# The first group's queues reordered, and phi's noise added by accumulating transfers

### Which function is being tuned?

```python
Q = layernorm(x) @ Wq + bq; K = ctx @ Wk + bk; V = ctx @ Wv + bv
scores = where(key_mask, Q @ K.T / sqrt(512), -1e9)
x = x + softmax(scores) @ V @ Wo + bo
h = layernorm(x)
real = h @ cos(theta + theta_noise)     # 512 x 512 each
imag = h @ sin(phi + phi_noise)
out = x + sqrt(real * real + imag * imag)
```

### What does the change do?

Phi's noise is no longer loaded into a tile and added by GpSimd. GpSimd issues two DMA transfers that add it, from DRAM, onto the loaded phi. The second half of theta's sum goes from GpSimd to VectorE. ScalarE centres two of the four chunks of Wq. The scale of vw is made from the root of the sum of its squares (squares with a running sum on ScalarE, one matmul with ones, a power on GpSimd) in place of its largest magnitude (a reduction, a transpose, a second reduction, a matmul, a reciprocal). The softmax subtracts the maximum and sums within the exponential, one instruction for each tile. The queues of the first group get another order on every engine: all four transposes are issued before the loads of the group after next, the first product no longer waits for the second batch's values, and its wait on the cosines is per half.

```diff
 (SP)
-                sp.dma_start(angle_n[part][:, cols_], n_dram[:, cols_]).then_inc(ld_angle[part][half], 16)
+                if part == 0:
+                    sp.dma_start(angle_n[part][:, cols_], n_dram[:, cols_]).then_inc(ld_angle[part][half], 16)
...
-            transpose_h(0, [0, 1, 2])
+            transpose_h(0, [0, 1, 2, 3])
             sp.wait_ge(scores_mm, 2)
             load_xT(0, 1)
             sp.wait_ge(x2_made, TILES)
             load_x(0, 1)
-            transpose_h(0, [3])
 (POOL)
+            def add_noise(half):
+                pool.wait_ge(ld_angle[1][half], 16)
+                cols_ = slice(HALF * half, HALF * half + HALF)
+                pool.dma_start(angle_w[1][:, cols_], phi_noise[:, cols_], accum_op=ALU.add).then_inc(phi_summed[half], 16)
...
             rstd_of_x(0)
             sum_angle(0, 0)
-            sum_angle(0, 1)
+            add_noise(0)
+            add_noise(1)
             rstd_first(0)
             rstd_first(1)
-            sum_angle(1, 0)
             rstd_first(2)
-            sum_angle(1, 1)
             rstd_first(3)
+            pool.wait_ge(vw_norm_read, 1)
+            nc.gpsimd.tensor_tensor(vw_norm_inv[:, :], vw_norm[:, :], minus_half[:, 0:1], ALU.pow).then_inc(vw_norm_inverted, 1)
 (PE)
+                    if first and k % 2 == 0:
+                        pe.wait_ge(w_ready, 2 * part + k // 2 + 1)
...
+            feed_first(0, 0)
             pe.wait_ge(vw_ready, 2)
-            pe.wait_ge(w_ready, 2)
-            feed_first(0, 0)
             feed_first(1, 0)
-            pe.wait_ge(key_max_made, 1)
-            nc.tensor.transpose(pT_bank[0:1, 0:KEYS], key_max[:, :], ident[0:KEYS, 0:KEYS]).then_inc(key_max_mm, 1)
+            pe.wait_ge(key_norm_made, 1)
+            nc.tensor.matmul(pT_bank[:, 0:1], ones_keys[:, :], key_norm[:, :], start=True, stop=True).then_inc(vw_norm_mm, 1)
             feed_first(2, 0)
-            pe.wait_ge(vw_max_made, 1)
-            nc.tensor.matmul(pT_bank[:, P:P + 1], ones_row[:, :], vw_max[:, :], start=True, stop=True).then_inc(vw_max_mm, 1)
             feed_first(3, 0)
             scores(2, 0)
-            pe.wait_ge(w_ready, 4)
             feed_first(0, 1)
             pe.wait_ge(vw_stacked, 3 * 16)
             attend(1, 1, 0)
+            attend(1, 1, 1)
             feed_first(1, 1)
-            attend(1, 1, 1)
+            attend(1, 1, 2)
             feed_first(2, 1)
-            attend(1, 1, 2)
+            attend(1, 1, 3)
             feed_first(3, 1)
-            attend(1, 1, 3)
 (ACT)
-                nc.scalar.activation(probs[:, :, :], shifted[:, :, :], ACT.Exp).then_inc(probs_made, 1)
+                for j in range(TILES):
+                    last = nc.scalar.activation(probs[:, j, :], logits[:, j, :], ACT.Exp, bias=minus_top[:, j:j + 1],
+                                                accum_out=total[:, j:j + 1])
+                last.then_inc(probs_made, 1)
...
+            act.wait_ge(pT_mm, 1)
+            nc.scalar.activation(probsT[:, :], pT_bank[0:KEYS, :], ACT.Copy).then_inc(pT_copied, 1)
             act.wait_ge(half_pi_made, 1)
             sine(0, 0)
-            act.wait_ge(pT_mm, 1)
-            nc.scalar.activation(probsT[:, :], pT_bank[0:KEYS, :], ACT.Copy).then_inc(pT_copied, 1)
             sine(0, 1)
             high_first(0)
             high_first(1)
+            act.wait_ge(vw_ready, 2)
+            nc.scalar.activation(vw_squares[:, :, :], vw[:, :, :], ACT.Square, accum_out=key_norm[:, :]).then_inc(key_norm_made, 1)
+            high_first(2)
             turns_of(1, 0)
-            high_first(2)
+            high_first(3)
             turns_of(1, 1)
-            high_first(3)
             sine(1, 0)
             square_first(0, 0)
+            sine(1, 1)
             square_first(1, 0)
-            sine(1, 1)
 (DVE)
             softmax_shift(0, 0)
+            sum_angle(0, 1)
             reduce_angle(0, 0)
             reduce_angle(0, 1)
             softmax_total(0)
             dve.wait_ge(ld_bo, 16)
             values_ready(0)
-            low_half_of_sine(0, 0)
             residual(0, 0, 0)
             stats_ready(0, 0)
             mean_of_x2(0, 0)
+            low_half_of_sine(0, 0)
...
             normal_first(1)
+            values_ready(1)
             residual(0, 0, 2)
...
             low_half(0, 1)
-            values_ready(1)
...
             low_half(0, 2)
-            reduce_angle(1, 0)
             normal_first(3)
-            dve.wait_ge(vw_ready, 2)
-            nc.vector.tensor_reduce(key_max[:, :], vw[:, :, :].rearrange("p b d -> p (b d)"), AX.X,
-                                    ALU.max, apply_absolute_value=True).then_inc(key_max_made, 1)
+            stats_of_x(1, 0)
             low_half(0, 3)
-            reduce_angle(1, 1)
-            stats_of_x(1, 0)
             dve.wait_ge(stats1_made, 2)
             mean_of_x(1)
+            reduce_angle(1, 0)
...
+            reduce_angle(1, 1)
...
+            softmax_shift(1, 1)
             low_half_of_sine(1, 0)
-            softmax_shift(1, 1)
...
             dve.wait_ge(vw_hi_ready, 1)
             nc.vector.scalar_tensor_tensor(out=vw_lo[:, :, :], in0=vw[:, :, :], scalar=vw_scale[0:KEYS, 0:1],
                                            in1=vw_stack[0][0:KEYS, :, :], op0=ALU.mult,
                                            op1=ALU.subtract).then_inc(vw_lo_ready, 1)
+            low_half_of_sine(1, 1)
             low_probs(1)
```

More of the change, by code:

```diff
@@ L114, in build @@
         vw_stack = [sb(f"vw_stack{i}", [P, BATCH, DIM], F16) for i in range(2)]
[L115 to L119, removed]
+        ones_keys = sb("ones_keys", [KEYS, P])
+        vw_squares = sb("vw_squares", [KEYS, BATCH, DIM])
+        key_norm = sb("key_norm", [KEYS, 1])
+        vw_norm = sb("vw_norm", [P, 1])
+        vw_norm_inv = sb("vw_norm_inv", [P, 1])
+        wq_minus_mean = sb("wq_minus_mean", [P, CH])
         vw_scale = sb("vw_scale", [P, 1])
@@ L135, in build @@
         logits = sb("logits", [P, TILES, KEYS])
-        shifted = sb("shifted", [P, TILES, KEYS])
-        top = sb("top", [P, TILES])
+        minus_top = sb("minus_top", [P, TILES])
         probs = sb("probs", [P, TILES, KEYS])
@@ L179, in build @@
         warm_made = sem("warm_made")
-        wq_stats_made, wq_mean_made, wq_centred = sem("wq_stats_made"), sem("wq_mean_made"), sem("wq_centred")
+        wq_stats_made, wq_mean_made = sem("wq_stats_made"), sem("wq_mean_made")
+        wq_centred = [sem(f"wq_centred{k}") for k in range(CH)]
         a_mm, c_mm = sem("a_mm"), sem("c_mm")
@@ L184, in build @@
         vw_mm, vw_ready = sem("vw_mm"), sem("vw_ready")
-        key_max_made, key_max_mm = sem("key_max_made"), sem("key_max_mm")
-        vw_max_made, vw_max_mm, vw_max_read = sem("vw_max_made"), sem("vw_max_mm"), sem("vw_max_read")
+        key_norm_made, vw_norm_mm = sem("key_norm_made"), sem("vw_norm_mm")
+        vw_norm_read, vw_norm_inverted = sem("vw_norm_read"), sem("vw_norm_inverted")
+        wq_minus_mean_made = sem("wq_minus_mean_made")
         vw_scale_made = sem("vw_scale_made")
         vw_hi_ready, vw_lo_ready, vw_stacked = sem("vw_hi_ready"), sem("vw_lo_ready"), sem("vw_stacked")
-        angle_summed = [sem("theta_summed"), sem("phi_summed")]
+        theta_summed = [sem("theta_summed0"), sem("theta_summed1")]
+        phi_summed = [sem("phi_summed0"), sem("phi_summed1")]
         turns_made = sem("turns_made")
@@ L200, in build @@
         stats1_made, mean1_made, eps1_added, rstd1_made = (sem(f"{n}") for n in ("stats1_made", "mean1_made", "eps1_added", "rstd1_made"))
-        scores_mm, scores_read, top_found, shifted_made = (sem(f"{n}") for n in ("scores_mm", "scores_read", "top_found", "shifted_made"))
-        probs_made, total_made, inv_total_made = sem("probs_made"), sem("total_made"), sem("inv_total_made")
+        scores_mm, scores_read, top_found = (sem(f"{n}") for n in ("scores_mm", "scores_read", "top_found"))
+        probs_made, inv_total_made = sem("probs_made"), sem("inv_total_made")
         pT_mm, pT_copied = sem("pT_mm"), sem("pT_copied")
@@ L324, in _ @@
             nc.gpsimd.memset(p_split[:, :, STACK:2 * P], 0.0).then_inc(pad_made, 1)
-            nc.gpsimd.memset(ones_row[:, :], 1.0)
+            nc.gpsimd.memset(ones_keys[:, :], 1.0)
             nc.gpsimd.memset(ident[:, :], 0.0).then_inc(consts_made, 1)
@@ L335, in sum_angle @@
                 nc.gpsimd.tensor_tensor(angle_w[part][:, cols_], angle_w[part][:, cols_], angle_n[part][:, cols_],
-                                        ALU.add).then_inc(angle_summed[part], 1)
+                                        ALU.add).then_inc(theta_summed[half], 1)
+            def add_noise(half):
+                pool.wait_ge(ld_angle[1][half], 16)
+                cols_ = slice(HALF * half, HALF * half + HALF)
+                pool.dma_start(angle_w[1][:, cols_], phi_noise[:, cols_], accum_op=ALU.add).then_inc(phi_summed[half], 16)
             def rstd_of_x(m):
@@ L414, in _ @@
```

(86 more changed lines are left out.)

### Where does the old version spend its time?

How to read it: one execution, slowest core, us unless ns; L and a number is a source line. 1 busy time by engine, 2 the same in 40 slices (tenths; PEclk the granted TensorE clock), 3 DMA queues, 4 the chain that set the end, 5 groups by cost and what they waited for, 6 DMA issues and landing times.

```text
span 259.8 us, 3890 instructions
## 1 busy us (share of the span) xinstructions
PE 240.3 (92%) x1250; PEld 136.5 (53%) x1250; DVE 185.0 (71%) x361; ACT 135.1 (52%) x191; POOL 60.2 (23%) x152
## 2 busy tenths in 40 slices
PE   7979896948999797999999999999999999999993
PEld 2969345323744235644764476448544854444462
DVE  1776999997179688678787877787778773865452
ACT  2203832374232592577367547844694559356542
POOL 1007146421035203310331132023302330032000
PEclk9999999795999999999999999999999999999999
DMA  6999942491304675299449726873678234424522
GB/s 202 390 413 417 413 184 56 77 335 29 79 3 81 203 178 226 45 235 250 164 81 242 242 122 124 210 273 103 152 178 309 68 69 92 161 44 81 182 103 81
DMA packets 48525, 44.80 MB, mean 172 GB/s; under 512 B 42518, under 2 KB 42774, under 8 KB 45309
## 3 DMA queue, kind: packets, MB, share of 16 engines
q1 hardware_dynamic: 47845, 44.42, 56.3%
q10 hardware_dynamic: 664, 0.18, 0.3%
HBM read 25.66 MB, written 8.39 MB: 131 GB/s over the span
## 4 chain that ended last, share of the span: by engine, by line
PE 66%; DMA 11%; DVE 10%; ACT 3%; SPq 3%; issue 3%; POOL 2%; DVEq 0%; ACTq 0%; POOLq 0%
PE im L474 7%; PE im L475 7%; PE im L476 7%; PE re L474 7%; PE re L475 7%; PE re L476 7%; DMA angle_n<-in_theta_noise 6%; PE score_bank L495 6%; DMA hT<-h_split 3%; PE att L453 2%; DMA xTb<-in_xT 2%; PE att L451 2%; DVE x L922 2%; PE re L508 2%; PE im L512 2%
## 5 line engine op out<-in xcount | busy, mean ns | idle before, releaser
L474 PE MATMUL im<-w_hi,hT 128*128 128x512 f16 x104 | 40.4, 389 | 4.1 <-DMA hT<-h_split 2.2
L474 PE MATMUL re<-w_hi,hT 128*128 128x512 f16 x104 | 40.2, 386 | 2.3 <-DVE vw L985 2.1
L476 PE MATMUL im<-w_hi,hT 128*128 128x512 f16 x104 | 40.4, 389 | 0.0
L475 PE MATMUL im<-w_lo,hT 128*128 128x512 f16 x104 | 40.4, 389 | 0.0
L476 PE MATMUL re<-w_hi,hT 128*128 128x512 f16 x104 | 40.2, 386 | 0.0
L475 PE MATMUL re<-w_lo,hT 128*128 128x512 f16 x104 | 40.0, 384 | 0.0
L687 ACT ACTIVATE h<-x,shift,rstd 128x512 f32<-128x512 f32 x28 | 22.7, 809 | 33.2 <-POOL shift L362 33.2
L944 DVE SCALAR_TENSOR_TENSOR h_split<-h,h_split 128x512 f16<-128x512 f32 x32 | 22.0, 688 | 18.0 <-ACT h_split L691 17.8
L495 PEld LDWEIGHTS score_bank<-a_keys,xTb 128*128 128x128 f32 x160 | 29.8, 190 | 9.0 <-issue 2.3
L922 DVE SCALAR_TENSOR_TENSOR x<-att,inv_total,xb 128x512 f32<-128x512 f32 x32 | 23.6, 739 | 10.2 <-PE att L453 9.3
L495 PE MATMUL score_bank<-a_keys,xTb 128*128 128x77 f32 x160 | 27.4, 253 | 1.8 <-DMA xTb<-in_xT 1.8
(11 more groups left out here) (160 smaller groups left out, 420.0 us busy)
## 6 DMA issues: line engine op xcount, KB each, us to landing
xTb<-in_xT SPq DMA_DIRECT2D x8, 1024.0 KB, 5.1
xb<-in_x SPq DMA_DIRECT2D x8, 1024.0 KB, 5.5
out_rows<-wv SPq DMA_DIRECT2D x7, 1024.0 KB, 3.9
wk<-in_Wk SPq DMA_DIRECT2D x2, 512.0 KB, 5.5
wqT<-in_WqT SPq DMA_DIRECT2D x4, 256.0 KB, 7.3
wv<-in_Wv SPq DMA_DIRECT2D x1, 1024.0 KB, 12.8
angle_w<-in_theta SPq DMA_DIRECT2D x2, 512.0 KB, 14.5
angle_n<-in_theta_noise SPq DMA_DIRECT2D x2, 512.0 KB, 15.5
```

What stands on the lines that cost most here:

```text
L474: nc.tensor.matmul(bank_[:, :], hT[j][:, 0, k, :], w_hi[part][:, k, :], start=(k == 0), stop=False)
L475: nc.tensor.matmul(bank_[:, :], hT[j][:, 0, k, :], w_lo[part][:, k, :], start=False, stop=False)
L476: last = nc.tensor.matmul(bank_[:, :], hT[j][:, 1, k, :], w_hi[part][:, k, :], start=False, stop=(k == CH - 1))
```

### How long did it take before?

| what | before |
|---|---|
| time, median of 3 runs (range) | 262.61 us (260.92 to 264.24) |
| profiled execution: time / span | 261.71 / 259.8 us |
| mean granted TensorE clock | 0.98 |
| TensorE busy | 240.3 us (92%) |
| VectorE busy | 185.0 us (71%) |
| ScalarE busy | 135.1 us (52%) |
| GpSimd busy | 60.2 us (23%) |
| chain that ended last: TensorE, DMA, VectorE | 66%, 11%, 10% |

### Faster or slower?

The kernel now needs 3.6% less time.

The changed kernel takes 252.87 us (median of four runs, 252.58 to 254.01; two further runs took 252.62 and 255.16 us) beside 263.0 us for the kernel before in the same runs (260.92 to 264.24). The ratio is 0.9641, with a 95% interval of 0.9575 to 0.9707: 0.0359 x 263.0 = 9.4 us less.

A forecast was written before the change was run, and what follows sets the result against it. TensorE bounds the kernel from about 90 us; before, the first group's chain through VectorE holds it up. Gains of 4.0 + 2.0 + 2.6 + 1.3 - 1.2 = 8.7 us give 254.0 us, range 248.0 to 260.0 us.

The forecast's parts named there:

- The sums on GpSimd: First group: two normalizations on VectorE stretched from 0.55 to 2.57 us beside phi's noise sums; transfers give back 4.0 us.
- The earlier copy of the transposed probabilities: First group: the copy ending at 32.26 us behind a sine and its rounding moves ahead of them, gaining about 2 us.
- The fourth transpose: First group: issued ahead of the loads instead of behind 2 MB of x, it takes 3.9 instead of 6.50 us, gaining 2.6.
- The clock: Twelve matmuls behind the fourth transpose took 0.43 instead of 0.22 us each; half of 2.6 us returns, 1.3 us.
- The statistics ahead of the fourth low half: First group: the fourth low half waits for statistics, 2.46 us, instead of a maximum of 1.21 us, costing 1.2 us.
- "What can be won lies in the first 80 us": Gains lie where TensorE idles or runs at a lower clock behind the first group's halves and transposes; no separate size.
- Work saved on VectorE and ScalarE in later groups is worth little: Later groups: TensorE bounds the kernel from about 90 us, so savings on these engines count little; no size given.
- The rival, slow accumulating transfers: GpSimd's issue or the landing beside the transposes is slow by some 9 us; time stays near 263 us; no separate chance.

### Why was the prediction right, and where its sum was not?

The forecast of 254.0 us held: the measured time is 252.87 us, where the kernel before took 263.0 us in the same runs. The main cause of the outcome is that VectorE's queue up to group 2's softmax, on which TensorE waited, got shorter in two places. Phi's noise by accumulating transfers gives about 4 us of it: put alone into the kernel before, they take it from 262.7 to 258.8 us. The new order around group 1's first attention gives about 4 us more: added to those transfers and the earlier transpose it takes the kernel from 257.8 to 253.5 us, and undone alone in the changed kernel it costs 6.4 us (259.3 us). The fourth transpose ahead of the loads gains nothing by itself (261.9 beside 262.7 us), but in the changed kernel putting it back behind them costs 4.0 us in the median (256.8 us, runs from 254.7 to 258.2). These three parts without the rest make 253.5 us.

Step by step:

- **The sums on GpSimd, forecast 4.0 us: right.** The two normalizations that took 2.57 and 2.56 us beside them take 0.54 and 0.55 us, and the transfers alone gain 3.9 us. With them alone the fourth low half comes 3.9 us sooner behind the first attention (16.68 instead of 20.57 us).
- **The earlier copy of the transposed probabilities, forecast 2 us: wrong.** The copy ends at 31.61 instead of 32.26 us, but the first attention starts at 33.54 instead of 32.41 us, because it also needs the projected values, and those are later (33.49 instead of 31.78 us). Their projection waits for the weights Wo, a wait that ends at 27.26 us (26.89 before). TensorE is done earlier with the work ahead of it, idles 2.72 us instead of 0.43, and then has a mean granted clock of 0.63 from 27 to 31 us, where it had 1.00. Its first four matmuls take 3.28 us instead of 1.94. The forecast followed one of two inputs; the other one was bound by a load.
- **The fourth transpose, forecast 2.6 us: too small in the trace, and not a gain of its own.** It lands 3.1 us after its issue instead of 6.5 (3.4 us). With this transpose alone moved ahead of the loads, TensorE waits 2.88 us for the transposed probabilities of group 1 instead, which stand behind VectorE's softmax and scale, and the clock behind that wait is 0.60 on average; the time stays (261.9 beside 262.7 us). As a term it can't be added: with the stretched normalizations gone as well, it still adds no more than 0.9 us (257.8 beside 258.8 us).
- **The clock, forecast 1.3 us: too small.** All twelve matmuls behind the transpose run at 0.22 us, which gives back 2.5 us; eight more, between 44.8 and 48.2 us, do so as well (8 x 0.21 = 1.7 us), but there TensorE then waits 1.79 us for the third transpose, and the third product starts no earlier. Some 1.3 us go back at the projection (3.28 - 1.94).
- **The statistics ahead of the fourth low half, forecast 1.2 us back: right.** From the start of the fourth normalization to the end of that low half it takes 51.51 + 0.68 - 48.66 = 3.53 us instead of 52.30 + 0.68 - 50.71 = 2.27 us, 1.3 us more.
- **"What can be won lies in the first 80 us": wrong.** TensorE waited 1.93, 0.39 and 1.82 us between 88 and 100 us, 4.1 us in all. The forecast had no term for them. The new order around group 1's first attention removes all but 0.88 us: VectorE takes the statistics of the next x at 64.13 us, in its wait for the first attention (before at 77.56 us, between two residuals), the second attention follows the first at once, and the last square of the imaginary part no longer stands behind exponentials that wait for VectorE. The table by stretch that the forecast read shows it: TensorE was busy 8.71 us of 80 to 90 and 27.0 us of 90 to 120.
- **Work saved on VectorE and ScalarE in later groups is worth little: right.** With the longer softmax put back in all groups the kernel takes 254.5 us, at the same ratio within the interval.
- **The rival, slow accumulating transfers: did not come.** GpSimd issues them in 1.07 and 0.86 us, and they land 5.8 and 7.4 us after their issue, the later by 35.02 + 7.4 = 42.4 us, 4 us before ScalarE asks for phi at 46.34 us.

So a missing term of about 4 us stood in for one of 2 us that was lost and for another that does not add. The forecast was right in its largest term and its direction; that its sum of 8.7 us came so close to the 9.4 us of the ratio was luck.

What stays open: how much of the loss at the projection is due to the x loads, which are issued 1.9 us earlier (20.32 instead of 22.25 us) beside Wo; that was not tried.

### What carries over to other kernels?

Look for operations of one engine that are several times longer than the same operation elsewhere in the trace, see what runs on the engine beside them, and move that away; here 2.4 us of additions cost another engine 2.0 us each time. Where two inputs end a wait, follow both back to a load before a gain is booked. When one queue is on the path in several places, gains need not add: list every wait of the bound engine up to the stage where it is busy without a gap, and ask of each change which wait ends last once it is made.

### What did the runs show of the hardware that was not expected?

- Reaching a wait earlier was followed by a lower clock. After an idle time of 2.72 us instead of 0.43 TensorE's granted clock was 0.63 on average from 27 to 31 us instead of 1.00, and the same four matmuls took 3.28 us instead of 1.94. In all five kernels in which TensorE idled 2.3 to 3.5 us ahead of this projection, the granted clock was then down to 0.50 to 0.52 in a stretch of 2 us between 28 and 32 us; in the five in which it idled 0.98 us or less it was 1.00 from 26 to 32 us. With only the fourth transpose moved ahead of the loads, 2.88 us of waiting were followed by four microseconds at 0.60.
- An accumulating transfer of 512 KB from DRAM onto SBUF landed 6.6 us after its issue (median of two), and cost GpSimd about 1 us of issuing instead of a sum of 2.34 and 2.43 us.
- VectorE and GpSimd delay each other both ways: the adding of epsilon took 1.07 us instead of 0.19 beside a low half of the cosines (36.49 us in the changed kernel).
